# Expert layer 2 in four parts with runs of their own, routing of layer 1 ahead of its expert tiles, small matmul sums in separate banks

## The edit

Layer 1 keeps two runs of four groups; layer 2 gets four runs of two groups, each of 2 x 8 x 2 + 7 = 39 tiles, so there are 2 x 71 + 4 x 39 = 298 tiles. All eight groups of layer 1 are now routed through the same loop with places for other steps, the folding of the weights is cut into steps (`p`) that the plans lay between them, and all five plan strings are new. Each group has its own slot buffer, where four were taken in turn. The two sums of the decays (`cum`) go to the bank `M[2]` of the mix and no longer to the bank `BR` that routing and the check use, so several waits between them are dropped.

```diff
-CUT = 4
-HALVES = [range(0, CUT), range(CUT, GROUPS)]
-RUN_TILES = [len(h) * GT * K2 + E - 1 for h in HALVES]
+PARTS = [[range(0, 4), range(4, 8)], [range(0, 2), range(2, 4), range(4, 6), range(6, 8)]]
+RUNS = [(layer, groups) for layer in range(2) for groups in PARTS[layer]]
+LAYER2 = len(PARTS[0])
+RUN_TILES = [len(groups) * GT * K2 + E - 1 for _, groups in RUNS]
...
-        slots = [main.take([P, GT, K2], U32) for _ in range(4)]
+        slots = [main.take([P, GT, K2], U32) for _ in range(GROUPS)]
...
             elif half == 0:
                 pe.wait_ge(r["x2_ready"], g + 1)
-                pe.wait_ge(m["exps_ready"], min(g + 2, GROUPS))
-                pe.wait_ge(r["placed"], k)
                 pe.wait_ge(m["checked"], g + 1)
...
-            if n:
-                pe.wait_ge(m["k_ready"], min(g + 2, GROUPS))
             pe.matmul(BR[:, 0:(GT + 1) * E], ones_bf[:, :], flat(before[:, 0:GT + 1, :]), start=True, stop=False)
...
-            if k >= 4:
...
-                v.wait_ge(scattered[q], (old - HALVES[q % 2][0] + 1) * 16 * GT * K2)
-            v.tensor_copy(slots[k % 4], slot).then_inc(r["placed"], 1)
+            if n:
+                v.wait_ge(scattered[run_of(0, g)], (place_in_run(0, g) + 1) * 16 * GT * K2)
+            v.tensor_copy(slots[g], slot).then_inc(r["placed"], 1)
...
         def mix_pe_cum(g):
             pe.wait_ge(m["decay_ready"], g + 1)
+            pe.wait_ge(m["Gm_ready"], g * 2 + 1)
             after(pe, m["checked"], g)
-            if g >= 2:
-                pe.wait_ge(r["placed"], GROUPS + g - 1)
-            pe.matmul(BR[:, CUM], tri, flat(a_log), start=True, stop=True)
-            pe.matmul(BR[:, TOT], ones[:, :], flat(a_log), start=True, stop=True).then_inc(m["cum_made"], 1)
+            pe.matmul(M[2][:, CUM], tri, flat(a_log), start=True, stop=True)
+            pe.matmul(M[2][:, TOT], ones[:, :], flat(a_log), start=True, stop=True).then_inc(m["cum_made"], 1)
...
             fill = Fill(PLAN_PE, u=(experts_pe_up, LAST_SLOT), b=(experts_pe_batch, LAST_SLOT), r=(route2_pe, 11 * GROUPS),
+                        c=(check_pe, 2 * GROUPS), p=(set_up, E + 2))
             for g in range(GROUPS):
                 for half in range(2):
-                    if g >= CUT:
-                        fill()
+                    fill()
                     route_pe_T(0, g, half)
+                if g > 0:
+                    fill()
+                    route_pe_rank(0, g - 1)
                 for t in range(GT):
-                    if g >= CUT:
-                        fill()
+                    fill()
                     route_pe_gate(0, g, t)
...
-                if g == CUT - 1:
-                    route_pe_rank(0, g)
-                    set_up()
-                    pe.wait_ge(wab_kept, E)
-                    pe.wait_ge(setup_kept, 5)
```

More of the change, by code:

```diff
@@ L23, with run_of, place_in_run, ends_run @@
 INNER, STATE, HEADS, HD = 256, 64, 4, 64
-CUT = 4
-HALVES = [range(0, CUT), range(CUT, GROUPS)]
-REG = max(len(h) for h in HALVES) * GT * P + P
-RUN_TILES = [len(h) * GT * K2 + E - 1 for h in HALVES]
-HT = max(RUN_TILES)
-HMAX = max(len(h) for h in HALVES)
+PARTS = [[range(0, 4), range(4, 8)], [range(0, 2), range(2, 4), range(4, 6), range(6, 8)]]
+RUNS = [(layer, groups) for layer in range(2) for groups in PARTS[layer]]
+LAYER2 = len(PARTS[0])
+HMAX = max(len(groups) for _, groups in RUNS)
+REG = HMAX * GT * P + P
+RUN_TILES = [len(groups) * GT * K2 + E - 1 for _, groups in RUNS]
+HT = max(RUN_TILES)
+def run_of(layer, g):
+    return next(q for q, (layer_, groups) in enumerate(RUNS) if layer_ == layer and g in groups)
+def place_in_run(layer, g):
+    return g - RUNS[run_of(layer, g)][1][0]
+def ends_run(layer, g):
+    return g == RUNS[run_of(layer, g)][1][-1]
 REG_ALL = TOK + P
@@ L61 @@
 C_N = C_TOK + GT
-GAP = [7, 7, 7]
+GAP = 7
 L_UP, L_HT, L_DN, L_END = 2, 4, 5, 6
[L67 to L73, removed]
+START, FIRST = [4], [0]
+for tiles_ in RUN_TILES[:-1]:
+    START.append(START[-1] + tiles_ + GAP)
+    FIRST.append(FIRST[-1] + tiles_)
+LAST_SLOT = START[-1] + RUN_TILES[-1] + L_END
 XR, YO, EV, HH = 8, 8, 8, 4
 def tile_of(slot):
-    for r in range(4):
-        if 0 <= slot - START[r] < RUN_TILES[r % 2]:
+    for r in range(len(RUNS)):
+        if 0 <= slot - START[r] < RUN_TILES[r]:
             return r, slot - START[r], FIRST[r] + slot - START[r]
@@ L99, in up_to @@
 def up_to(slot):
-    return sum(max(0, min(slot - START[r] + 1, RUN_TILES[r % 2])) for r in range(4))
+    return sum(max(0, min(slot - START[r] + 1, RUN_TILES[r])) for r in range(len(RUNS)))
 class Fill:
@@ L143 @@
[L143 to L147, removed]
@@ L155 @@
[L155 to L159, removed]
@@ L241, in dram @@
             return nc.dram_tensor(name, shape, F32).ap()
-        xg = [dram(f"rows_by_expert{r}", (E * REG + SPARE, ROW)) for r in range(4)]
-        ys = [dram(f"results_by_tile{r}", (RUN_TILES[r] * P, D)) for r in range(2)]
-        yg = [dram(f"results_by_token{r}", (K2 * TOK + 2 * SPARE, D)) for r in range(2)]
+        xg = [dram(f"rows_by_expert{r}", (E * REG + SPARE, ROW)) for r in range(len(RUNS))]
+        ys = [dram(f"results_by_tile{r}", (RUN_TILES[r] * P, D)) for r in range(LAYER2)]
+        yg = [dram(f"results_by_token{r}", (K2 * TOK + 2 * SPARE, D)) for r in range(len(RUNS) - LAYER2)]
         x1d = dram("layer1", (TOK, D))
@@ L284, in macaron @@
         cnt_i = main.take([P, E], I32)
-        zidx = [main.take([P, E], I32) for _ in range(4)]
-        tab_row, tab_expert = [main.take([P, HT + 1], I32) for _ in range(4)], [main.take([P, HT + 1], I32) for _ in range(4)]
-        exp_f = [main.take([P, HT]) for _ in range(4)]
+        zidx = [main.take([P, E], I32) for _ in RUNS]
+        tab_row, tab_expert = [[main.take([P, HT + 1], I32) for _ in range(3)] * 2 for _ in range(2)]
+        exp_f = [main.take([P, HT]) for _ in range(3)] * 2
         row_f = main.take([P, HT])
@@ L344, in macaron @@
         A_exp, wab_made, wab_kept = sem("A_exp"), sem("wab_made"), sem("wab_kept")
-        zeroed, swept = [sem(f"zeroed{n}") for n in range(4)], [sem(f"swept{n}") for n in range(4)]
+        zeroed, swept = [sem(f"zeroed{n}") for n in range(len(RUNS))], [sem(f"swept{n}") for n in range(len(RUNS))]
         tab_ready, zidx_ready = sem("tab_ready"), sem("zidx_ready")
-        scattered = [sem(f"scattered{n}") for n in range(4)]
+        scattered = [sem(f"scattered{n}") for n in range(len(RUNS))]
         dve_own, passed = sem("dve_own"), sem("passed")
@@ L418, in rows_of, with one_hot @@
             return slice(g * GT, (g + 1) * GT)
-        def half_of(g):
-            return 0 if g < CUT else 1
         def route_banks(n):
             return ((M[0], M[1]), (M[2], M[3])) if n == 0 else ((BR, BR), (BR,))
-        def one_hot(g):
-            return OHs[:, g - HALVES[half_of(g)][0], :, :, :]
+        def one_hot(n, g):
+            return OHs[:, place_in_run(n, g), :, :, :]
         def route_pe_T(n, g, half):
@@ L608, in find_places @@
         def find_places(ch, q):
-            n = len(HALVES[q]) * GT * K2
+            groups = RUNS[q][1]
+            n = len(groups) * GT * K2
             ch(v.tensor_tensor(shift_e, tend, ntl, ALU.subtract))
@@ L619, in find_places @@
             ch.sync()
-            at = slice(HALVES[q][0], HALVES[q][-1] + 1)
+            at = slice(groups[0], groups[-1] + 1)
             ch(v.tensor_tensor(flat(places[:, at, :, :]), row_f[:, 0:n], flat(slot_f)[:, 0:n], ALU.add))
@@ L638, in store_of @@
         def store_of(s):
-            n = 0 if s < FIRST[2] else 1
-            return n, (s - n * FIRST[2]) % YO, (s - n * FIRST[2]) // YO + 1
+            n = 0 if s < FIRST[LAYER2] else 1
+            return n, (s - n * FIRST[LAYER2]) % YO, (s - n * FIRST[LAYER2]) // YO + 1
         def expert_of(j):
@@ L738, in experts_sp_store @@
             tile = tile_of(slot - L_DN)
-            if tile and tile[0] < 2:
+            if tile and tile[0] < LAYER2:
                 q, j, s = tile
@@ L746, in experts_pool @@
             tile = tile_of(slot - L_DN)
-            if tile and tile[0] >= 2:
+            if tile and tile[0] >= LAYER2:
                 q, j, s = tile
                 n, u, count = store_of(s)
-                wait_on(pool, e["row_ready"], s + 1 - FIRST[2])
+                wait_on(pool, e["row_ready"], s + 1 - FIRST[LAYER2])
                 wait_on(pool, e["kept"], batches(slot))
-                pool.indirect_dma_start(yg[q - 2], bass.IndirectOffsetOnAxis(ap=y_row[:, u:u + 1], axis=0),
+                pool.indirect_dma_start(yg[q - LAYER2], bass.IndirectOffsetOnAxis(ap=y_row[:, u:u + 1], axis=0),
                                         ev[:, slot % EV, E_Y], None).then_inc(e_stored[n][u], 16)
         def run_stored(eng, q):
-            end = FIRST[q] + RUN_TILES[q % 2] - FIRST[q // 2 * 2]
+            n = RUNS[q][0]
+            end = FIRST[q] + RUN_TILES[q] - n * FIRST[LAYER2]
             for u in range(YO):
```

(199 more changed lines are left out.)

168 lines of the change are left out of this document (73 added, 95 removed).

## What the kernel has to compute

```python
x = x + 0.5 * ffn(layernorm(x))                 # expert layer 1
x = x + attn(layernorm(x))                      # state-space layer ("mix" in the kernel)
x = x + 0.5 * ffn(layernorm(x))                 # expert layer 2, same weights

def ffn(x):                                     # E, K, H, F, R = 8, 2, 128, 256, 64
    gate_hidden = einsum('nh,erh->ner', x, W_A)
    scores = sqrt(sum(gate_hidden ** 2, axis=-1))
    topk_scores, topk_idx = top_k(scores, 2)    # two of eight experts for each token
    topk_w = softmax(topk_scores)
    g, up = einsum('ner,efr->nef', gate_hidden, W_B), einsum('nh,efh->nef', x, W_up)
    y = einsum('nef,ehf->neh', silu(g) * up, W_down)
    ...                                         # sum of a token's two experts, by topk_w

def attn(x):                                    # z, x_ssm, B, C, dt = in_proj(layernorm(x))
    h = clip(dA_t * h + x_t * B_t, -10, 10)     # scan over the 512 steps; y_t = C_t . h
    ...                                         # then skip, gate, layernorm, out_proj, layernorm
```

## Where the time went without the edit

| | |
|---|---|
| time, median of 3 runs | 1207.61 us (1207.38 to 1210.36) |
| the profiled execution: its own time, its span | 1206.49 us, 1204.2 us |
| PE busy | 994.6 us (83%), 4248 instructions |
| DVE busy | 776.2 us (64%), 3057 |
| ACT busy | 634.6 us (53%), 1379 |
| POOL busy | 582.7 us (48%), 602 |
| chain that ended last, by engine | PE 41%, DVE 32%, issue 9%, POOL 8%, ACT 7%, DMA 3% |

### Profiler output for the unedited kernel

How to read it: one execution, slowest core, us unless ns; L and a number is a source line. 1 busy time by engine, 2 the same in 40 slices (tenths; PEclk the granted TensorE clock), 3 DMA queues, 4 the chain that set the end, 5 groups by cost and what they waited for, 6 DMA issues and landing times.

```text
span 1204.2 us, 19118 instructions
## 1 busy us (share of the span) xinstructions
PE 994.6 (83%) x4248; PEld 571.9 (47%) x4257; DVE 776.2 (64%) x3057; ACT 634.6 (53%) x1379; POOL 582.7 (48%) x602
## 2 busy tenths in 40 slices
PE   5758879999989898998857768899898887799950
PEld 2223345555556555555433334556545454465630
DVE  4965893222448778588777988989878462723324
ACT  3323545555785857547356435765745544355530
POOL 0577477002761610431777767275373675345530
PEclk9866999999999999799967969999999988999985
DMA  9312234322521201110121221222111232722234
GB/s 264 120 52 70 64 101 129 87 75 77 139 67 49 73 19 54 45 54 18 44 68 40 68 53 39 59 57 57 42 49 43 68 100 84 228 83 73 76 99 143
DMA packets 109303, 94.26 MB, mean 78 GB/s; under 512 B 16992, under 2 KB 97504, under 8 KB 108928
## 3 DMA queue, kind: packets, MB, share of 16 engines
q1 hardware_dynamic: 92352, 57.92, 18.1%
q0 software_dynamic: 16832, 35.03, 9.4%
HBM read 48.58 MB, written 48.63 MB: 81 GB/s over the span
## 4 chain that ended last, share of the span: by engine, by line
PE 41%; DVE 32%; issue 9%; POOL 8%; ACT 7%; DMA 3%; SPq 0%; DVEq 0%; POOLq 0%; ACTq 0%
PE bank L658 13%; PE bank L669 9%; POOL rows_by_expert L564 6%; PE bank L1002 4%; PE bank L679 3%; DVE arena L470 3%; DVE arena L398 2%; PE bank L1054 2%; DVE arena L721 2%; DVE arena L837 2%; PE bank L1042 2%; PE bank L674 2%; PE bank L458 2%; PE bank L1058 2%; DVE arena L845 2%
## 5 line engine op out<-in xcount | busy, mean ns | idle before, releaser
L564 POOL DMA_INDIRECT rows_by_expert<-arena x256 | 256.6, 1002 | 162.8 <-DVE arena L557 88.9
L658 PE MATMUL bank<-WUG,arena 128*128 x568 | 307.0, 627 | 14.3 <-DVE arena L721 11.2
L721 DVE TENSOR_TENSOR arena<-arena,bank 128x256 f32<-128x256 f32 x284 | 118.1, 418 | 238.9 <-ACT arena L701 235.4
L693 ACT ACTIVATE arena<-bank 128x512 f32<-128x512 f32 (+2 forms) x304 | 172.8, 568 | 184.7 <-PE bank L679 171.9
L669 PEld LDWEIGHTS bank<-WDT,arena 128*128 128x128 f32 x1136 | 158.9, 196 | 186.0 <-issue 184.8
L752 POOL DMA_INDIRECT results_by_token<-arena x142 | 138.3, 974 | 176.1 <-ACT arena L693 133.2
L669 PE MATMUL bank<-WDT,arena 128*128 x1136 | 199.4, 300 | 22.0 <-ACT arena L693 21.4
L816 POOL DMA_INDIRECT arena<-results_by_tile,arena x128 | 125.4, 980 | 115.2 <-DMA results_by_tile<-arena 77.8
L701 ACT ACTIVATE arena<-bank,arena 128x256 f32<-128x256 f32 x284 | 133.8, 473 | 88.2 <-PE bank L658 86.7
L458 PE MATMUL bank<-WAT,arena 128*128 128x512 f32 x256 | 142.8, 670 | 27.4 <-ACT arena L465 25.7
L679 PE MATMUL bank<-cst,arena 128*128 128x128 f32 x568 | 113.0, 282 | 23.6 <-DVE arena L721 23.3
(11 more groups left out here) (196 smaller groups left out, 1375.4 us busy)
## 6 DMA issues: line engine op xcount, KB each, us to landing
arena<-rows_by_expert SPq DMA_DIRECT2D x284, 66.0 KB
results_by_tile<-arena SPq DMA_DIRECT2D x142, 64.0 KB, 1.7
arena<-results_by_token SPq DMA_DIRECT2D x8, 1024.0 KB, 6.6
rows_by_expert<-arena POOLq DMA_INDIRECT x256, 2.3
layer<-arena SPq DMA_DIRECT2D x8, 512.0 KB, 3.3
out<-arena SPq DMA_DIRECT2D x8, 512.0 KB, 3.6
results_by_token<-arena POOLq DMA_INDIRECT x142, 2.3
rows_by_expert<-no_rows SPq DMA_DIRECT2D x4, 528.0 KB, 10.0
```

What stands on the lines that cost most here:

```text
L564: pool.indirect_dma_start(xg[2 * n + half_of(g)], bass.IndirectOffsetOnAxis(ap=slots[k % 4][:, t, c:c + 1], axis=0), X[:, g * GT + t, :], ...
L658: pe.matmul(B[s % 2][:, :], ev[:, (slot - L_UP) % EV, E_XT], WUG_[:, bass.ds(expert_of(j) * (2 * F), 2 * F)], start=True, stop=True).then_ ...
L693: act.activation(ev[:, slot % EV, first:end], B[2][:, first:end], ACT.Copy).then_inc(e["kept"], 1)
L721: v.tensor_tensor(hh[:, s % HH, :], sg[:, s % 2, :], B[s % 2][:, 0:F], ALU.mult).then_inc(e["h_ready"], 1)
```

## Measured

Faster: a run takes 3.0% less time than it did.

| | before | after |
|---|---|---|
| time, median | 1207.49 us (1203.27 to 1210.36) | 1172.03 us (1167.76 to 1173.59) |
| ratio to before, 95% interval | | 0.9703 (0.9664 to 0.9743) |
| the profiled execution: its own time, its span | 1206.49 us, 1204.2 us | 1173.02 us, 1171.3 us |
| mean granted clock of TensorE over the span | 0.91 | 0.932 |

The account below looks back on a forecast made before the run. The prediction took TensorE to bound most of the span, unevenly, with holes in the mix. Its terms, -67 - 20 + 42 + 8 = -37 us, gave 1170 us, with a range from 1125 to 1213.

Parts of the forecast that it names:

- The last run: Layer 2's last run, behind the mix: 39 tiles and not 71, 32 fewer at 2.1 us, -67 us.
- The end: Combining behind the last run: only two groups are combined after it, -20 us.
- The start: Layer 1's tiles begin behind more routing, but weight folding no longer stands alone: charged 8 us.
- The mix: 46 tiles come earlier, 97 us of work; 55 us fill TensorE's holes, so the mix ends about 42 us later.
- The dropped waits are worth little: Waits on the shared bank: dropping them gains little, since they release engines that have other work; no size given.
- The other side that I named: VectorE paces the mix, no hole filled, 30 us lost at start: +40 us, 1248 us; slower by over 0.3%: 0.17.

## Review

### Why the prediction was right, and where its terms were not

The main cause: cutting layer 2 into four runs lets its first tiles run while the mix still goes on and leaves holes in TensorE, so the run that stands alone behind the mix has 39 tiles and not 71, and two groups and not four are combined behind it. All but the new start (four runs, their order, the separate bank) gave 26.1 us of the 35.5; the new start alone gave 10.3; moving the decay sums back to the shared bank changed nothing (1169.6 against 1172.0 us). Under the new order, which was laid for four runs, four took 1172.0 us and two 1227.1. By the traces the 32.9 us by which the profiled span fell are -9.9 at the start, +61.6 in the mix, -70.7 in the last run and -13.9 at the end.

The forecast was 1170 us, from four terms. The gain came from the places that it named, the last run and the end. But two of the terms were off by about 20 us each way and cancel, so the hit to 2 us is luck, and the largest cost came in the main from something that it had no term for.

- The last run, -67 us for 32 tiles fewer at 2.1 us. It went from 140.6 to 69.9 us, -70.7. A tile takes 1.82 us in the middle of the new last run; the old last run's 140.6 us for 71 tiles are 1.98 us each, with the combining of groups 0 to 3 beside it (that this is the reason was not tested).
- The end, -20 us because two groups are combined behind the last run and not four. It went from 47.4 to 33.5 us, -13.9: TensorE's wait for the combining fell from 31.0 to 20.8 us and not to half.
- The start, charged +8 us because the first tiles come behind more routing. This step failed in its sign: the start alone made the kernel 10.3 us faster. The first tiles did not come later: the first up-projection started at 126.1 us in that kernel and at 126.0 before, and TensorE did more ahead of it (114 matmuls and not 87 from 60 to 120 us). The first layer's last up-projection started at 558.9 us and at 568.8 before. That the folding of the weights, which stood alone before, made the room is likely and was not tested by itself.
- The mix, charged +42 us: 46 tiles at 2.1 us, less 55 us of holes that they fill. This is the term that was mis-sized, and for the wrong reason. From the kernel with the new start alone to the changed one, the start of the last run moved from 1006.3 to 1067.9 us, +61.6. It is two things.
  The tiles in the holes are cheaper than I thought: taking out the 39 tiles of groups 0 and 1 saved 14.3 us, 0.37 us a tile, where +42 us for 46 tiles is 0.91 each, holes counted. They run in time that was idle in part, and they raise the clock: from 600 to 700 us the granted clock was 0.77 without them and 1.00 with them, 0.5 being 1.2 GHz and 1.0 being 2.4 GHz, and 24 gate matmuls of the routing took 12.47 us and not 14.68. In steps of 2 us, all fifty of this stretch stand at 1.00 with the tiles; without them 23 stand at 1.00, 20 at 0.50 and seven between. The Trainium skill, in TensorE: Matmul & The Clock Gate, section What's actually happening, has the clock at either of two rates, by how busy TensorE has been recently; this trace agrees, since 0.77 and 1.00 are the means of the same stretch with 254 and 453 matmuls, and 0.50 and 1.00 are the levels that the short steps show.
  What the forecast left out is the last group's scatter. The last run cannot start before it, and it came 66 us later than before (1060.6 and 994.9 us); TensorE waits 22.9 us for it and the first load behind it. Before, the run ahead of the last one still had tiles until 1011 us, so nothing showed of this wait. The moved tiles are only a part of the delay. With the new start alone the last scatter was at 985.0 us; with the new order but layer 2 in two runs, no tile more ahead, at 1026.7; with four runs but without the tiles of groups 0 and 1 at 1045.5, and there the last run still started 47 us later than with the new start alone. So 42 of the 76 us from the first of these kernels to the changed one stand with the new order of the mix's and the routing's steps. Which of these steps holds the last group back stays open, and whether its routing can be put ahead of the tiles was not tried.
- "The dropped waits are worth little" held, for the place of the sums under the new order; the other dropped waits were not put back alone. The order in which routing and check take turns also changed. It carries no gain alone: with layer 2 put back to two runs under the new order the kernel took 1227.1 us, where two runs under the order of before, with the new start, took 1196.7, though that order was laid for four runs. What four runs would give under the order of before was not tried.

The other side that I named, with VectorE setting the pace and the 46 tiles filling no hole, did not happen: VectorE was busy for 88% of the time from 600 to 700 us, and 199 matmuls more still went through.

### What to carry to other kernels

When one engine's work stands alone at the end while it has holes earlier, cut the work finer so that its first part can start before the last of its inputs is there, even if each piece adds padding: here the last run became 70.7 us shorter, and the stretch ahead of it 61.6 us longer, with 46 tiles more in it. Price a moved piece by the stretch that it moves to, not by its time where it runs alone, and look at the granted clock there. Then follow the chain from the last input to the last piece, here routing, scatter and load of one group: where a new order of the steps makes it later, as here by 66 us, it eats most of what the shorter last piece gives.

### What the runs showed of the hardware

Filling TensorE's idle time made the matmuls beside it shorter: 24 gate matmuls took 14.68 us at a granted clock of 0.77 and 12.47 us at 1.00, with 199 matmuls more in the same 100 us. It did not make the work as a whole faster: 228 matmuls of other work stood in these 100 us, and 254 without the filling. Over the whole span 126 matmuls more went with 3.6 us less of busy time. A scatter of 128 rows occupied GpSimd for 0.96 us, and the next one started 0.30 us after it, so the 16 scatters of a group take 20 us (16 x 1.26) when they stand back to back.
